# Layer 1 of a graph network on one core: the bias of the second weight as one product of twelve rows with 512 columns

## The chip, the cores and the metric

The kernel runs on one core of a Trainium2 chip, in one launch. The metric is the device time of that launch in microseconds (us). Engines are named as in the profile: PE (TensorE's products) and PEld (its weight loads), DVE (VectorE), ACT (ScalarE), POOL (GpSimd), SP (SyncE, here a queue of transfers); a "q" behind a name is that engine's DMA queue.

## The reference

`x` has 50,000 rows of 128 numbers, `src` and `dst` are 25,000 edges, sorted by `dst`. What is computed, cut to its core:

```python
def edge_conv(x, src, dst, W1, b1, W2, b2):
    x_i, x_j = x[dst], x[src]
    h = concatenate([x_i, x_j - x_i], axis=-1)
    m = leaky(h @ W1 + b1) @ W2 + b2
    return segment_sum(m, dst, num_segments=50000)

h = relu(layernorm(x))
h = leaky(layer_norm(edge_conv(h, src, dst, W1_0, b1_0, W2_0, b2_0), g0, b0))
h = leaky(layer_norm(edge_conv(h, src, dst, W1_1, b1_1, W2_1, b2_1), g1, b1))
return x + h
```

All tensors are float32. A node to which n edges lead gets its `b2` n times, so the sum over a node's edges contains the term n * b2. That term is what the change is about.

## The kernel before, in words

**Tiles and groups.** The edges lie in 196 tiles of 128; four tiles (K = 4) make a group, and a layer goes through 49 groups of 512 edge slots. Since the edges are sorted by `dst`, the edges of one node stand side by side. For each slot the kernel forms the sum over all edges of the same node that stand within 8 slots of it, by a product with a matrix of zeros and ones (`e_same`: do two slots have the same `dst`?). The count of such neighbours, n, stands for every slot in the tensor `counts` in DRAM (bf16); a group's 512 counts are loaded into `e_count`, one row for each of three parts.

**The bias in three parts.** `b2` is float32. It is cut into three bf16 parts, which lie in the three rows (PARTS = 3) of `bias_rows`; a product of the three equal rows of counts with these three rows gives n * b2 in nearly full precision. In layer 0 (line 913) the bias is the weight and the 512 counts of a group stream through in one product. In layer 1 (line 1005) it is the other way round: the counts of one tile (3 rows, 128 columns) are loaded as the weight, and the 128 columns of the bias stream through. So there are four such products for a group, one for each tile, each followed by the tile's product with the second weight `w2c` (line 1008, float32), which adds to the same 128 columns of the PSUM bank `b_e`. The order on PE is bias, weight, bias, weight, and so on, four times. "The block" below means these eight products of one group.

**Layer 1 as a pipeline.** Every engine has a program of its own, written out by hand as a loop over steps `s`; they meet at semaphores. In a step of layer 1, PE does the following, in this order: it spreads the line of `dst` numbers over the partitions (line 988); multiplies group `s` by the first weight (line 995); places one window of nodes (line 895, `place`: a product of a one-hot matrix with 112 rows read back from DRAM); does the block of group `s - 3` (lines 1005 and 1008); starts the next bank of sums with a product of zeros over 512 columns (line 915) and adds the same-node sums of group `s - 1` (line 903); and places a second window (line 895). The windows begin some steps later than the rest and go on after the last group; a window is 512 of the output's rows.

In the same step DVE normalizes an earlier group's block (line 859, out of `b_e`, which frees it), takes the leaky step of two windows (849), adds the gathered rows to the first product (870), takes its leaky step (875), compares `dst` numbers (743) and makes two one-hot matrices (728, 731). ACT squares the block's four tiles (703) and copies sums and windows out of PSUM (710, 611). POOL gathers the rows of group `s + 2` with four indirect transfers (576) and adds `x` to two finished windows (590). SP loads lines, counts (513) and windows (526); ACT's queue loads `x` (453) and stores rows and results (489, 468).

**Before layer 1.** A preamble of some 45 us reads and checks the edges and makes the constants and counts; SP writes the counts to DRAM at line 1052. Layer 0 then runs to about 600 us, with the same counts.

**What the change touches.** The shape of `counts` (line 58) and its write (1052); `e_count` and its loads (215, 513); the block on PE (1003 to 1009); the use of `e_count` in layer 0 (913); and the constants (1132 to 1137 on DVE, 536 on SP).

Of the kernel before, what the change touches and what calls it, by code (L numbers as in the profile page):

```python
# [6 lines left out]
BF16 = mybir.dt.bfloat16  # L7
# [5 lines left out]
P = 128  # L13
# [4 lines left out]
K = 4  # L18
# [5 lines left out]
RC = 3  # L24
# [3 lines left out]
PARTS = 3  # L28

def build(nc, x, src, dst, weights, out):
# [25 lines left out]
    dst_dram = nc.dram_tensor("dst_lines", [EDGE_TILES, WIDE], F32, kind="Internal").ap()  # L57
    count_dram = nc.dram_tensor("counts", [SLOTS], BF16, kind="Internal").ap()
    b_dram = nc.dram_tensor("b_rows", [SLOTS + P, D + 1], F32, kind="Internal").ap()
# [3 lines left out]
    with ExitStack() as ctx:  # L63
        def sb(name, shape, dt=F32):
            return ctx.enter_context(nc.sbuf_tensor(name, shape, dt))

        def sem(name):
            return ctx.enter_context(nc.semaphore(name))
# [42 lines left out]
        const_rows = sb("const_rows", [1, 2, D])  # L111
        LINE_OUT = 16 * 4
        line_counts = sb("line_counts", [LINES, 1])
# [51 lines left out]
        MASKS = 9  # L165
        CONSTS = 10
        COLS_MADE = 2
# [11 lines left out]
        ident_cast, shifts_made, runs_summed = sem("ident_cast"), sem("shifts_made"), sem("runs_summed")  # L179
        row_hand = sem("row_hand")  # L180
        vecs_spread, vecs_made, const_summed = sem("vecs_spread"), sem("vecs_made"), sem("const_summed")
# [32 lines left out]
        e_m = sb("e_m", [P, RM, K, D])  # L214
        e_count = sb("e_count", [PARTS, RC, COLS], BF16)
        e_line = sb("e_line", [P, RB, K, WIDE])
# [275 lines left out]
        def sp_fast(sp):  # L492
# [12 lines left out]
            def load_count(l, q):  # L505
                if q >= RC:
                    if l == 0:
                        sp.wait_ge(y_summed[0], max(q - RC, 1))
                    else:
                        sp.wait_ge(m_finished, q - RC + 1)  # L510
                elif l == 1:
                    sp.wait_ge(y_summed[0], GROUPS)
                sp.dma_start(e_count[:, q % RC, :], count_dram[q * COLS:(q + 1) * COLS].partition_broadcast(PARTS)).then_inc(count_in[q % RC], 16)

# [18 lines left out]
            for s in range(-2, STEPS[0] + 1):  # L533
                if s == 4:
                    sp.wait_ge(consts_made, 1)
                    sp.dma_start(w_win[W:W + 1, :, :, 0:D].rearrange("p w k d -> p (w k) d"), const_rows[0:1, 0, :].unsqueeze(1).to_broadcast([1, RW * K, D])).then_inc(const_out, 16)
                if active(s + LINE_AHEAD):
                    load_line(0, s + LINE_AHEAD)
                if active(s - 1):
                    load_count(0, s - 1)  # L540
                for w in windows(s - R0 - 5):
                    sp.wait_ge(nodes_made, w + 1)
                    store_nodes(sp, 0, w)
                if active(s - R0 - 2):
                    load_windows(0, s - R0 - 2)
                if active(s - R0):
                    store_rows(sp, 0, s - R0)
# [333 lines left out]
        def tensor_fast(pe):  # L881
# [17 lines left out]
            def sum_same(l, y, made):  # L899
# [9 lines left out]
                if l == 0:  # L909
                    if y == 0:  # L910
                        pe.wait_ge(consts_made, 1)
                    pe.wait_ge(count_in[y % RC], 16 * uses(y, RC))
                    nc.tensor.matmul(flat(b_y[y % 2]), bias_rows[:, 0, :], e_count[:, y % RC, :], start=True, stop=False)
                else:
                    nc.tensor.matmul(flat(b_y[y % 2]), zero_row[0:1, 0:P], zero_row[0:1, :], start=True, stop=False)  # L915
# [63 lines left out]
            for s in range(STEPS[1]):  # L979
# [19 lines left out]
                if active(t):  # L999
                    need(pe, rows_made[1], t)  # L1000
                    if t == 0:
                        pe.wait_ge(y_normed, GROUPS)
                    pe.wait_ge(count_in[t % RC], 16 * in_layer(1, t, RC, GROUPS))
                    for k in range(K):
                        nc.tensor.matmul(b_e[:, k, :], e_count[:, t % RC, k * P:k * P + P], bias_rows[:, 1, :], start=True, stop=False)  # L1005
                        if k == 0:
                            pe.wait_ge(yT_copied[1], t + 1)
                        last = nc.tensor.matmul(b_e[:, k, :], e_yT[:, k * P:k * P + P], w2c[:, :], start=False, stop=True)  # L1008
                    last.then_inc(m_finished, 1)
# [8 lines left out]
        def _(sp):  # L1018
# [32 lines left out]
            sp.wait_ge(counts_made, 1)  # L1051
            sp.dma_start(count_dram.rearrange("(p c) -> p c", c=ROW), run_counts[:, :]).then_inc(line_out, 16)
            sp.wait_ge(line_out, LINE_OUT)
# [72 lines left out]
        def _(dve):  # L1126
# [6 lines left out]
            nc.vector.memset(w_win[96:P, :, :, :], 0.0).then_inc(consts_set, 1)  # L1133
            nc.vector.memset(blank[:, :], -1.0).then_inc(consts_set, 1)
            nc.vector.memset(part_weights[:, :], 1.0).then_inc(consts_set, 1)
            dve.wait_ge(consts_set, 9)
            nc.vector.memset(part_weights[0:1, :], 256.0).then_inc(consts_set, 1)
# [148 lines left out]
```

## Time and profile before

| | |
|---|---|
| median of 3 runs | 1097.09 us (1095.47, 1097.09, 1108.49) |
| the profiled execution | 1108.52 us, span 1106.8 us |
| mean granted clock of PE in the span | 0.876 |
| PE busy | 946.9 us (86%) |
| DVE busy | 825.6 us (75%) |
| POOL busy | 745.0 us (67%) |
| ACT busy | 598.2 us (54%) |

A span is one profiled execution, seen from the first to the last instruction. "Busy" of PE is modelled: products are pipelined, and the gap between two that do not overlap is in part counted as busy, so PE's time is better read from the starts of its groups than from its busy time.
### The profile page before, as it was taken

How to read it: one execution, taken by the hardware profiler on the slowest of the kernel's cores; microseconds unless marked ns; L12 is line 12 of the kernel's file. 1: busy time of each engine (PE TensorE's matmuls, PEld its weight loads, DVE VectorE, ACT ScalarE, POOL GpSimd, SP SyncE). 2: the span in 40 equal slices, each digit the busy share in tenths (PEclk: the TensorE clock that was granted, in tenths of full speed). 3: DMA queues.
4: the chain of work that ended last, by engine and by line, in shares of the span. 5: the costliest groups of instructions: out<-in, count | busy, mean ns of one | idle time of the engine just before them, and what ended most of it. 6: DMA issues, size and time to landing. Idle time of an engine off the chain costs nothing.

```text
span 1106.8 us, 22238 instructions
## 1 busy us (share of the span) xinstructions
PE 946.9 (86%) x5903; PEld 765.1 (69%) x5903; DVE 825.6 (75%) x2329; ACT 598.2 (54%) x1632; POOL 745.0 (67%) x705
## 2 busy tenths in 40 slices
PE   1567879898898998899875499999999999999974
PEld 1355667776777777777675377788877878878763
DVE  6765777887878887887662134599979988999873
ACT  0245878887888888888872111343334333433431
POOL 4877777777777777777200275488878888888344
PEclk9977999999999999999996555698879969998865
DMA  1222568877788787778655424499979988998886
GB/s 36 79 72 75 139 163 206 213 189 202 193 205 208 211 197 204 210 197 206 160 136 143 112 63 104 118 260 243 253 204 264 251 226 231 266 252 240 230 235 177
DMA packets 336531, 204.03 MB, mean 184 GB/s; under 512 B 30729, under 2 KB 320724, under 8 KB 336404
## 3 DMA queue, kind: packets, MB, share of 16 engines
q1 hardware_dynamic: 188532, 99.85, 36.4%
q10 hardware_dynamic: 129056, 64.16, 20.1%
q0 software_dynamic: 18816, 38.57, 13.5%
q8 instruction: 49, 0.80, 0.3%
q14 instruction: 78, 0.64, 0.2%
HBM read 124.92 MB, written 77.52 MB: 183 GB/s over the span
## 4 chain that ended last, share of the span: by engine, by line
PE 29%; POOL 27%; issue 21%; DVE 9%; ACT 6%; DMA 5%; SPq 3%; DVEq 0%; POOLq 0%; ACTq 0%
POOL e_x L576 14%; POOL e_x L569 13%; PE psum L903 7%; PE psum L895 7%; PE psum L1008 6%; PE psum L995 3%; DMA b_rows<-e_rows 2%; PE psum L1005 2%; SPq L526 2%; DMA e_x<-in_x,src_cols 2%; DVE e_rows L859 1%; DVE e_same L743 1%; ACT e_n L626 1%; DVE e_hidT L870 1%; PE psum L915 1%
## 5 line engine op out<-in xcount | busy, mean ns | idle before, releaser
L576 POOL DMA_INDIRECT e_x<-h_rows,src_cols x196 | 215.6, 1100 | 153.8 <-DMA h_rows<-w_out 92.5
L895 PE MATMUL psum<-w_win,w_oh 113*128 113x128 f32 x1568 | 246.0, 308 | 31.0 <-ACT w_out L606 19.7
L895 PEld LDWEIGHTS psum<-w_win,w_oh 113*128 113x128 f32 x1568 | 226.2, 222 | 37.3 <-issue 29.9
L576 POOL DMA_INDIRECT e_x<-in_x,src_cols x196 | 202.9, 1035 | 59.7 <-issue 58.2
L569 POOL DMA_INDIRECT e_x<-in_x,dst_idx x196 | 193.7, 988 | 73.4 <-issue 58.5
L903 PE MATMUL psum<-e_same,e_m 128*128 128x136 f32 (+2 forms) x1168 | 192.0, 314 | 0.0
L903 PEld LDWEIGHTS psum<-e_same,e_m 128*128 128x128 f32 x1168 | 169.0, 219 | 25.0 <-issue 24.1
L611 ACT ACTIVATE e_v<-psum 128x512 f32<-128x512 f32 x98 | 58.6, 598 | 184.9 <-PE psum L895 153.4
L731 DVE TENSOR_TENSOR w_oh<-node_iota,w_rel 112x512 f32<-112x512 f32 x196 | 141.9, 724 | 6.7
L792 DVE BATCH_NORM_STATS2 n_stats<-e_x 128x6 f32<-128x128 f32 x392 | 80.7, 279 | 69.2 <-DMA e_x<-in_x,src_cols 67.9
L703 ACT ACTIVATE e_yn<-psum 128x128 f32<-128x128 f32 x196 | 51.6, 278 | 114.7 <-PE psum L1008 113.0
L1008 PE MATMUL psum<-w2c,e_yT 128*128 128x128 f32 x392 | 107.2, 360 | 0.0
L875 DVE SCALAR_TENSOR_TENSOR e_m<-e_hidT 128x512 f32<-128x512 f32 x49 | 93.8, 1915 | 1.7
L626 ACT ACTIVATE e_n<-e_x,n_shift,n_inv 128x128 f32<-128x128 f32 x196 | 80.5, 490 | 0.7 <-DVE n_shift L826 0.5
L606 ACT ACTIVATE w_out<-psum 128x512 f32<-128x512 f32 x98 | 58.3, 595 | 35.7 <-PE psum L895 16.1
L657 ACT ACTIVATE e_yn<-psum,n_shift,n_inv 128x128 f32<-128x128 f32 x196 | 73.7, 462 | 6.4 <-DVE n_shift L826 5.6
L1008 PEld LDWEIGHTS psum<-w2c,e_yT 128*128 128x128 f32 x392 | 65.8, 211 | 14.9
L728 DVE TENSOR_SCALAR w_rel<-w_win,group_neg 112x4 f32<-112x4 f32 x196 | 50.2, 256 | 29.6 <-DMA w_win<-b_rows 29.5
L962 PEld LDWEIGHTS psum<-w,e_h1T 128*128 128x128 f32 x392 | 52.3, 196 | 24.9 <-issue 19.6
L995 PE MATMUL psum<-w1d,e_h1T 128*128 128x128 f32 x392 | 66.8, 322 | 0.0
L995 PEld LDWEIGHTS psum<-w1d,e_h1T 128*128 128x128 f32 x392 | 56.4, 222 | 15.1 <-issue 15.1
L949 PE MATMUL psum<-ident,e_n 128*128 128x128 f32 x196 | 32.0, 288 | 38.8 <-ACT e_hT L636 38.8
(163 smaller groups left out, 1684.0 us busy)
## 6 DMA issues: line engine op xcount, KB each, us to landing
w_win<-b_rows SPq DMA_DIRECT2D x784, 56.4 KB
h_rows<-w_out SPq DMA_DIRECT2D x98, 256.0 KB
e_line<-dst_lines SPq DMA_DIRECT2D x49, 288.0 KB
b_rows<-e_rows SPq DMA_DIRECT2D x49, 258.0 KB
b_rows<-e_rows ACTq DMA_DIRECT2D x49, 258.0 KB
e_x<-in_x ACTq DMA_DIRECT2D x49, 256.0 KB, 4.1
out<-e_x ACTq DMA_DIRECT2D x49, 256.0 KB, 4.9
w_out<-in_x ACTq DMA_DIRECT2D x36, 256.0 KB, 3.6
```

Source lines behind the costliest of these rows:

```text
L569: pool.indirect_dma_start(e_x[:, slot, 0, k, :], None, table, bass.IndirectOffsetOnAxis(dst_idx[:, g * K + k:g * K + k + 1], 0)).then_inc( ...
L576: pool.indirect_dma_start(e_x[:, slot, 1, k, :], None, table, bass.IndirectOffsetOnAxis(src_cols[:, g * K + k:g * K + k + 1], 0)).then_inc ...
L611: nc.scalar.activation(e_v[:, w % 2, :], flat(b_p), ACT.Copy).then_inc(nodes_sloped, 1)
L626: last = nc.scalar.activation(e_n[:, 0, k, :], e_x[:, g1 % RX, 0, k, :], ACT.Identity, bias=n_shift[:, 4 + k:5 + k], scale=n_inv[:, 4 + k: ...
L657: last = nc.scalar.activation(e_yn[:, k, :], b_e[:, k, :], ACT.Identity, bias=n_shift[:, k:k + 1], scale=n_inv[:, k:k + 1])
L731: nc.vector.tensor_tensor(w_oh[0:W, w % RH, :, :], node_iota[0:W, :, :], w_rel[0:W, w % RW, :].unsqueeze(2).to_broadcast([W, K, P]), ALU.i ...
L792: of_x = nc.vector.bn_stats(n_stats[:, 4 + 4 * c + k, :], e_x[:, s % RX, c, k, :])
L875: nc.vector.scalar_tensor_tensor(e_m[:, s % RM, :, :], z_rows[:, :, :], SLOPE, z_rows[:, :, :], ALU.mult, ALU.max).then_inc(hid_made[1], 1)
L895: last = nc.tensor.matmul(b_p[:, j, :], w_oh[0:W + 1, w % RH, j, :], w_win[0:W + 1, w % RW, j, 0:D], start=True, stop=True)
L903: return nc.tensor.matmul(flat(b_y[bank % 2])[:, at:at + hi - lo], e_m[:, g % RM, k, :], e_same[:, g % RM, k, lo:hi], start=False, stop=stop)
L995: last = nc.tensor.matmul(b_h[:, k, :], e_h1T[:, s, k * P:k * P + P], w1d[1][:, :], start=True, stop=True)
L1008: last = nc.tensor.matmul(b_e[:, k, :], e_yT[:, k * P:k * P + P], w2c[:, :], start=False, stop=True)
```

## The change

In layer 1 the four bias products of a group become one. Its weight is a block of twelve rows and 128 columns, the counts of the group's four tiles, three equal rows for each; the moving operand is a constant block `b2_block` of twelve rows and 512 columns that holds the three parts of the bias for tile k in the rows 3k to 3k + 2 and in the columns of tile k, and zeros elsewhere. It writes the whole bank, and the four products with `w2c` then add to it, one behind the other. The wait for `yT_copied` stands behind the one bias product, as it stood behind the first of four.

For this the counts are written to DRAM three times, tile by tile (three transfers in place of one), a load of counts has twelve rows of 256 bytes in place of three of 1 KB (in layer 0 too, where the rows are put side by side again), `b2_block` is set to zero by DVE at the start, and four small transfers on SP fill it in layer 0's step 4. PE waits for them once, before the first block.

```diff
-    count_dram = nc.dram_tensor("counts", [SLOTS], BF16, kind="Internal").ap()
+    count_dram = nc.dram_tensor("counts", [EDGE_TILES, PARTS, P], BF16, kind="Internal").ap()
...
-        LINE_OUT = 16 * 4
+        LINE_OUT = 16 * (3 + PARTS)
...
-        CONSTS = 10
+        CONSTS = 11
...
-        e_count = sb("e_count", [PARTS, RC, COLS], BF16)
+        e_count = sb("e_count", [K * PARTS, RC, COLS], BF16)
+        b2_block = sb("b2_block", [K * PARTS, K, D], BF16)
...
-                sp.dma_start(e_count[:, q % RC, :], count_dram[q * COLS:(q + 1) * COLS].partition_broadcast(PARTS)).then_inc(count_in[q % RC], 16)
+                tiles = count_dram[q * K:(q + 1) * K, :, :]
+                if l == 0:
+                    sp.dma_start(e_count[0:PARTS, q % RC, :].rearrange("c (k i) -> c k i", k=K), tiles.rearrange("k c i -> c k i")).then_inc(count_in[q % RC], 16)
+                else:
+                    sp.dma_start(e_count[:, q % RC, 0:P], tiles.rearrange("k c i -> (k c) i")).then_inc(count_in[q % RC], 16)
...
                 if s == 4:
                     sp.wait_ge(consts_made, 1)
+                    for k in range(K):
+                        sp.dma_start(b2_block[k * PARTS:(k + 1) * PARTS, k, :], bias_rows[:, 1, :]).then_inc(block_out, 16)
...
-                    nc.tensor.matmul(flat(b_y[y % 2]), bias_rows[:, 0, :], e_count[:, y % RC, :], start=True, stop=False)
+                    nc.tensor.matmul(flat(b_y[y % 2]), bias_rows[:, 0, :], e_count[0:PARTS, y % RC, :], start=True, stop=False)
...
                     pe.wait_ge(count_in[t % RC], 16 * in_layer(1, t, RC, GROUPS))
-                    for k in range(K):
-                        nc.tensor.matmul(b_e[:, k, :], e_count[:, t % RC, k * P:k * P + P], bias_rows[:, 1, :], start=True, stop=False)
-                        if k == 0:
-                            pe.wait_ge(yT_copied[1], t + 1)
-                        last = nc.tensor.matmul(b_e[:, k, :], e_yT[:, k * P:k * P + P], w2c[:, :], start=False, stop=True)
+                    if t == 0:
+                        pe.wait_ge(block_out, 16 * K)
+                    nc.tensor.matmul(flat(b_e), e_count[:, t % RC, 0:P], b2_block[:, :, :].rearrange("p k d -> p (k d)"), start=True, stop=False)
+                    pe.wait_ge(yT_copied[1], t + 1)
+                    for k in range(K):
+                        last = nc.tensor.matmul(b_e[:, k, :], e_yT[:, k * P:k * P + P], w2c[:, :], start=False, stop=(k == K - 1))
                     last.then_inc(m_finished, 1)
...
-            sp.dma_start(count_dram.rearrange("(p c) -> p c", c=ROW), run_counts[:, :]).then_inc(line_out, 16)
+            for c in range(PARTS):
+                sp.dma_start(count_dram[:, c, :].rearrange("(p a) c -> p a c", a=2),
+                             run_counts[:, :].rearrange("p (a c) -> p a c", a=2)).then_inc(line_out, 16)
...
+            nc.vector.memset(b2_block[:, :, :], 0.0).then_inc(consts_set, 1)
             nc.vector.memset(part_weights[:, :], 1.0).then_inc(consts_set, 1)
-            dve.wait_ge(consts_set, 9)
+            dve.wait_ge(consts_set, 10)
```

## Rows read from the trace of the kernel before

**Rows 1.** The page: PE's busy time and granted clock in 40 equal slices, tenths.

```profile
PE   1567879898898998899875499999999999999974
...
PEclk9977999999999999999996555698879969998865
```

**Rows 2.** Windows of layer 1: stretch, length, busy PE, PEld, DVE, ACT, POOL, clock, DMA share, GB/s.

```profile
640.00:711.00 71.00, 71.00 (x268) 52.85 (x267) 27.80 (x69) 13.43 (x69) 38.24 (x40) 0.52 0.35 88
711.00:785.00 74.00, 74.00 (x473) 59.48 (x472) 70.36 (x137) 28.58 (x118) 63.25 (x54) 0.93 0.92 245
785.00:836.00 51.00, 50.45 (x283) 40.88 (x284) 43.16 (x88) 18.08 (x77) 40.90 (x35) 0.80 0.85 228
...
1037.00:1066.00 29.00, 25.76 (x123) 20.66 (x123) 21.03 (x41) 9.82 (x44) 10.38 (x8) 0.72 0.83 222
```

**Rows 3.** Timeline, PE in one step at full clock: start, length, line, operation, idle before.

```profile
749.64 1.16 PE L995 MATMUL psum<-w1d,e_h1T 128*128 128x128 f32 x8
...
750.64 1.06 PE L895 MATMUL psum<-w_win,w_oh 113*128 113x128 f32 x8
...
751.63 0.22 PE L1005 MATMUL psum<-bias_rows,e_count 3*128 3x128 bf16 x1
...
753.93 0.39 PE L915 MATMUL psum<-zero_row 1*128 1x512 bf16 x1
...
754.24 1.67 PE L903 MATMUL psum<-e_same,e_m 128*128 128x8 f32 x12
...
759.06 0.22 PE L1005 MATMUL psum<-bias_rows,e_count 3*128 3x128 bf16 x1
```

**Rows 4.** Timeline, PE in one early step of layer 1, at half clock.

```profile
682.97 3.09 PE L903 MATMUL psum<-e_same,e_m 128*128 128x8 f32 x12
...
686.58 2.08 PE L995 MATMUL psum<-w1d,e_h1T 128*128 128x128 f32 x8
688.58 0.28 PE L1005 MATMUL psum<-bias_rows,e_count 3*128 3x128 bf16 x1
...
692.34 0.60 PE L915 MATMUL psum<-zero_row 1*128 1x512 bf16 x1
692.88 3.09 PE L903 MATMUL psum<-e_same,e_m 128*128 128x8 f32 x12
```

**Rows 5.** Timeline, POOL and DVE's line 875 in one later step of layer 1.

```profile
776.06 2.50 POOL L590 TENSOR_TENSOR e_x<-e_n,e_x 128x512 f32<-128x512 f32 x2
...
776.47 2.65 DVE L875 SCALAR_TENSOR_TENSOR e_m<-e_hidT 128x512 f32<-128x512 f32 x1
...
783.08 1.17 POOL L576 DMA_INDIRECT e_x<-h_rows,src_cols  x1 [0.30 <-issue]
...
784.26 2.50 POOL L590 TENSOR_TENSOR e_x<-e_hT,e_x 128x512 f32<-128x512 f32 x2
```

**Rows 6.** Timeline of layer 1's early steps: the first block, and POOL.

```profile
648.96 0.28 PE L1005 MATMUL psum<-bias_rows,e_count 3*128 3x128 bf16 x1
...
689.65 1.27 POOL L576 DMA_INDIRECT e_x<-h_rows,src_cols  x1 [4.89 <-DVE e_hidT L870]
```

**Rows 7.** Timeline, DVE's line 875, first and last of six in a row.

```profile
792.87 2.65 DVE L875 SCALAR_TENSOR_TENSOR e_m<-e_hidT 128x512 f32<-128x512 f32 x1
...
837.89 2.65 DVE L875 SCALAR_TENSOR_TENSOR e_m<-e_hidT 128x512 f32<-128x512 f32 x1
```

**Rows 8.** Timeline, PE: the starts of the last four blocks, first and last.

```profile
1036.28 0.22 PE L1005 MATMUL psum<-bias_rows,e_count 3*128 3x128 bf16 x1
...
1061.55 0.28 PE L1005 MATMUL psum<-bias_rows,e_count 3*128 3x128 bf16 x1
```

**Rows 9.** Timeline of the start, and SP's loads of counts (issue: shortest/median/longest ns).

```profile
41.32 0.31 SPq L1052 DMA_DIRECT2D counts<-e_h1T  x1
...
64.14 0.75 DVE L748 TENSOR_TENSOR e_same<-e_line,dst_cols 128x576 f32<-128x576 f32 x1
...
L513 SPq DMA_DIRECT2D e_count<-counts x98: 249/324/1158, 46.5 to 1048.4; - x98
```

More of the change, by code:

```diff
@@ L179, in build @@
         ident_cast, shifts_made, runs_summed = sem("ident_cast"), sem("shifts_made"), sem("runs_summed")
-        row_hand = sem("row_hand")
+        row_hand, block_out = sem("row_hand"), sem("block_out")
         vecs_spread, vecs_made, const_summed = sem("vecs_spread"), sem("vecs_made"), sem("const_summed")
```

## The prediction, made before the changed kernel was run

> **What bounds the kernel now.** I read the page first, for the stage. Layer 1 is what comes after about 600 us, and there the clock row drops from 9s to a mixture of 5 to 9, while the row of PE's busy time goes up from 8s and 9s to 9s throughout [rows 1]. Layer 0 hardly changes, so all gain must come out of the 460 us of layer 1. Read next, the windows by stretch cut it into four [rows 2]. In each PE counts as busy for nearly the whole time, but the clock differs: 0.52 up to 711 us, 0.93 after it, 0.80 in the stretch from 785 to 836 us (a second one like it follows at 887 to 939), 0.72 near the end. "Busy all the time" is therefore no answer to what bounds a step; the starts of groups in the timeline are.
>
> At full clock PE needs 7.43 us from one block to the next (751.63 to 759.06) [rows 3]. But POOL's row of work, two additions of 2.50 us together and then four gathers (the last at 783.08 us), comes again after 8.20 us (776.06 to 784.26), with gaps of up to 0.30 us that wait for no engine [rows 5]. DVE is bound to the same 8.20 us: its line 875 takes 2.65 us beside POOL's additions. So in the settled part of layer 1 the step is **POOL's 8.20 us**, and PE has 0.8 us to spare, which its dips to half clock use up. PE is the bound in three places only:
> - From the first block at 649 us until about 711 us the clock is at its low level. A step takes 9.91 us (682.97 to 692.88 in line 903) [rows 4], and POOL waits 4.89 us in it for DVE's line 870, which waits for PE [rows 6].
> - In the two stretches of clock 0.80, five steps of line 875 take 45.02 us (792.87 to 837.89) [rows 7] where POOL's pace would give 5 x 8.20 = 41.0. The excess is 4.0 us in each.
> - After POOL's last gather four blocks remain, from 1036.28 us on [rows 8]. POOL is busy for 10.4 us of 29 there [rows 2], and PE's chain goes on.
>
> **The change, part by part.** *The block.* At full clock it lasts from the first product of line 1005 to that of line 915: 753.93 - 751.63 = 2.30 us [rows 3]. Its successor is one bf16 product of 512 columns and four float32 products in a row. Line 915 is such a bf16 product with one row, followed by float32: 754.24 - 753.93 = 0.31 us. Line 995 is four float32 products of the same shape in a row: 750.64 - 749.64 = 1.00 us. Sum 1.31 us, so **0.99 us less** a step. At half clock: the block 692.34 - 688.58 = 3.76 us; line 915 0.54 us (692.88 - 692.34); line 995 2.00 us (688.58 - 686.58) [rows 4]; sum 2.54, so **1.22 us less**. What goes is the change to and fro between bf16 and float32, four times for each group. The bounds: a tile of today's block takes 2.30 / 4 = 0.575 us, one of line 995 0.25 us, so a bias product with its two switches costs 0.325 us. If one product of 512 columns with its switches cost four times that, 1.3 us, nothing would be saved; if it cost no more than one of 128 columns, 3 x 0.325 = 0.98 us would be, which is what the rows of line 915 give too. I take 0.99 and 1.22, since lines 915 and 995 differ from the new products in nothing but the number of rows of the weight and the bank.
>
> The rule that speaks against this is in the Trainium skill, "TensorE: Matmul & The Clock Gate", Back-to-back issue gap: products cost their columns plus a small constant each. By its table, four of 128 columns take 536 cycles and one of 512 takes 518, an estimate of 8 ns saved a step at full clock, or no change of the total. The rows above show 0.575 us for a tile of today's block against 0.25 for one of line 995, so I do not go by it; it is a rival below.
>
> *Where it counts.* Early: six blocks at low clock (649 us, then each 9.91 us, the last at 700 us), 6 x 1.22 = **7.3 us**. POOL's wait of 4.89 us a step covers nothing that comes up: at 9.91 - 1.22 = 8.69 us it still waits. The settled steps: nothing, POOL's 8.20 us stands; PE's need falls to 7.43 - 0.99 = 6.44 us and it idles more. The two slow stretches: PE leads there for four blocks or more, worth 0.99 to 1.22 us each, 4.0 to 4.9 us; more than the 4.0 us of excess cannot be had, so 2 x 4.0 = **8.0 us**. Their lower bound is nothing (if the clock falls elsewhere instead). Behind the last gather: four blocks, 2 to 2.5 at full and the rest at half clock, some 4.3 us; the transfers there are 0.83 busy [rows 2] and the windows follow them, so I take **3 us**, between 0 and 4.3. What is late next is POOL throughout layer 1, and transfers at the end.
>
> *Counts, constants, waits.* Loads of counts have twelve small rows in place of three large ones. The issue on SP takes 0.32 us (median), 1.16 at most [rows 9]: between nothing and 0.84 us each. A count is asked for a step of SP ahead of its block, so 8.20 us cover it: 0. Uncovered, it would be at most 49 x 0.84 = 41 us in a layer. The write of counts is three transfers of 0.31 us in place of one (0.62 us more), at 41 us; what comes behind them on SP, the lines for DVE's 748, is first used at 64.14 us [rows 9]: 0. The four transfers into `b2_block` (1.3 us of SP, between 0.25 and 1.16 each) go out behind a wait that stood there already, some 580 us ahead of the first block: 0, and PE's new wait for them is met. They delay SP's next line by that 1.3 us, a step ahead of its use. DVE's memset of twelve rows is bounded by 0.75 us, the duration of its far larger line 748 [rows 9], and lies where DVE waits for the edges: 0. The wait for `yT_copied` keeps its place behind one bias product; behind it, as before, are the float32 products. `b_e` is freed by the same line 859.
>
> *Sum.* 7.3 + 8.0 + 3 = 18.3 us off the profiled execution's 1108.52, which gives 1090. That execution is like the slowest of the three runs and 11.4 us above the median. A run at the median may have less time at low clock, so fewer of these microseconds to give back: I take 17 off 1097.09, **1080 us**.
>
> **The rivals.** *The clock rises earlier (faster).* A denser block also means more products per microsecond in the early part, where the clock stays low from step to step. At full clock and without windows a PE step would be 7.43 less two groups of line 895 (0.99 each, 750.64 to 751.63) less 0.99: 4.5 us, and POOL's gathers, 8.20 - 2.50 = 5.70 us, lead. That is 3 us less than 8.69 for each of up to six steps; with three of them 9 us more, 1071. For it: the clock rises at 711, just when line 895 adds dense work. Against: its other gaps stay. Chance 0.15.
>
> *No gain (the block costs its columns, or the new product's twelve rows cost the switches anyway; also the case that the change removes no time at all).* By the mechanism "columns only" the steps stay at 9.91 and 7.43 us, so 1097; if only the early steps gain, 1097 - 7 = 1090. Together 1090 to 1097, middle 1092. For it: PE is hidden by POOL in all but 6 + 10 + 4 of 49 steps. Against: 0.575 against 0.25 us. Chance 0.18.
>
> *PE idles and its clock falls (slower).* In the settled steps PE's idle time grows from 0.8 to 1.8 us of 8.20. If the clock then falls for several steps at a time, a step at low clock is 9.91 + 2 x 2.00 (line 895's two groups, at line 995's price) - 1.22 = 12.7 us, 4.5 above POOL's pace. Four such steps more than now use up the 18 us; nine make it 2% slower, ten give 1097 - 17 + 45 = 1125. For it: the clock does dip in stretches where PE has hardly a gap (0.93 from 711 to 785 us, with PE busy for 74.00 of 74.00) and falls further at 785 to 836 us, where PE has 0.55 us of idle time [rows 2]. Against: in layer 0 PE is busy for 0.8 to 0.9 of a slice, and the clock row there holds 9s [rows 1]. The skill's same page, A second HAM failure mode: psum-queue depth-cycling, has short idle times between groups of products make the clock oscillate; by that, this rival wins; layer 0's slices, with gaps and no fall, do not agree. Chance 0.07.
>
> **The numbers.** Forecast 0.60: 1080, its own range 1074 to 1088. The range over the cases reaches into the first rival (half of it, to 1067) and through the second to 1096; left out are the lower half of the first, the last, and a little of the second: 0.18. Two per cent, about what can be told from no change, is 22 us: below 1075 is faster, above 1119 slower. Faster: the first rival, 0.15, and the lower edge of the forecast, 0.07. Slower: half of the last, 0.04. The rest is no change, 0.74.
>
> **What would show it.** Right: 1005 has 49 products; from it to line 915 1.3 us at full and 2.5 us at half clock; early steps of 8.7 us; settled steps still 8.20 us by POOL; the two stretches of clock 0.80 short or gone. Wrong: a block of 2.0 us or more; settled steps under 8 us (POOL was not the bound); long stretches at half clock after 711 us; PE waiting for counts.

## The result and the profile after

The changed kernel takes 1049.22 us (median of 1051.49, 1046.09, 1046.95 and 1071.24) against 1097.66 for the kernel before on the same chip (1108.49, 1095.47, 1097.09, 1098.24). The ratio is 0.9506, with an interval of 0.9448 to 0.9564. Ratios are taken without the runs that stand clear above the fastest, here 1071.24, so they are not the quotients of the medians (0.956 here); such runs turn out below to be the program's own, so a ratio tells the gain of its quicker executions. The forecast was 1080, the range 1067 to 1096: the sign was right, and the gain was nearly three times as large as forecast. In two later sets of runs the changed kernel stood at 1067.0 and 1060.85, ratios 0.9574 and 0.9632; what it spreads over is found below.

The profiled execution took 1051.49 us, with a span of 1049.8. Lines lie 7 to 8 further down than before in the part that matters (875 is now 882, 870 is 877, 859 is 866, 849 is 856, 743 is 750, 731 is 738, 903 is 910, 915 is 922, 1005 is 1013 for the bias and 1016 for the float32 products, 576 is 583, 590 is 597).

The page after, PE's busy time and granted clock in 40 slices, answers to [rows 1]:

```profile
PE   1577788898889898988998647998888888888864
...
PEclk9998899999999999999999855999999999999965
```

Before, the clock row of layer 1 was a mixture of 5 to 9 and PE's row held 9s. Now the clock row holds 9s, and PE's row has gone down to 8s. PE is less busy and runs faster. The windows after, to be held against [rows 2] (stretch, length, busy PE, PEld, DVE, ACT, POOL, clock, DMA share, GB/s):

```profile
656.00:696.00 40.00, 39.96 (x279) 31.89 (x278) 31.45 (x76) 16.39 (x82) 31.28 (x32) 1.00 0.77 184
696.00:987.00 291.00, 252.34 (x1815) 208.23 (x1816) 285.72 (x572) 112.55 (x499) 246.58 (x225) 1.00 1.03 267
987.00:1050.00 63.00, 37.43 (x186) 32.39 (x185) 44.51 (x73) 16.57 (x56) 27.01 (x20) 0.64 0.83 224
```

The clock stands at 1.00 from 656 us to 987 us. PE, busy for the whole of most stretches before, now idles for 38.7 of 291 us.

Where the time went is read best from the starts of DVE's line 875 (882 after), one for each of layer 1's 49 steps. The times are read from the two timelines:

| part of the span | before, us | after, us | difference |
|---|---|---|---|
| up to the first of the 49 | 633.37 | 638.12 | +4.8 |
| first to tenth, nine steps | 77.80 | 49.44 | -28.4 |
| tenth to last, 39 steps | 326.12 | 299.08 | -27.0 |
| behind the last | 69.5 | 63.2 | -6.4 |
| span | 1106.8 | 1049.8 | -57.0 |

The first row lay between 630.7 and 637.4 us in seven later profiles of the new block and between 632.9 and 638.7 in four with the old layout of counts or the old block, so it is spread between executions and not a price of the change. The 27.0 us consist of 6.3 that 39 steps of 8.20 us did not explain before (326.12 - 319.8: the two slow stretches of [rows 7], 4.0 us each, less some short steps at the two ends) and of 39 x 0.53 = 20.7 from **a settled step that fell from 8.20 to 7.66 us**. "Settled" are the steps from the tenth on, when the windows run as well; the nine before are the early ones.

PE after, in the timeline, from the first block on, and further down one settled step (start, length, line, operation, idle before); it answers to [rows 3] and [rows 4]:

```profile
653.70 0.60 PE L1013 MATMUL psum<-b_block,e_count 12*128 12x512 bf16 x1
654.23 2.00 PE L1016 MATMUL psum<-w2c,e_yT 128*128 128x128 f32 x8
656.16 0.38 PE L922 MATMUL psum<-zero_row 1*128 1x512 bf16 x1
...
659.51 0.38 PE L1013 MATMUL psum<-b_block,e_count 12*128 12x512 bf16 x1
659.83 1.16 PE L1016 MATMUL psum<-w2c,e_yT 128*128 128x128 f32 x8
660.92 0.39 PE L922 MATMUL psum<-zero_row 1*128 1x512 bf16 x1
...
774.59 0.40 PE L995 MATMUL psum<-e_line,part_weights 2*128 2x288 bf16 x2 [0.49 <-DVE e_same L750]
...
777.48 0.39 PE L1013 MATMUL psum<-b_block,e_count 12*128 12x512 bf16 x1 [0.51 <-DVE e_rows L866]
```

The block takes 660.92 - 659.51 = 1.41 us at full clock (1.31 forecast, 2.30 before). The clock rises with the first block, at 656 us, where it rose at 708.5 before. In the settled step PE now waits for DVE twice, 1.00 us together. Now the other side, POOL and two lines of DVE in that step, which answers to [rows 5]:

```profile
771.38 1.24 POOL L583 DMA_INDIRECT e_x<-h_rows,src_cols  x1 [0.16 <-issue]
772.92 0.94 POOL L583 DMA_INDIRECT e_x<-h_rows,src_cols  x1 [0.30 <-issue]
773.02 0.69 DVE L882 SCALAR_TENSOR_TENSOR e_m<-e_hidT 128x512 f32<-128x512 f32 x1
774.17 0.94 POOL L583 DMA_INDIRECT e_x<-h_rows,src_cols  x1 [0.30 <-issue]
775.42 0.94 POOL L583 DMA_INDIRECT e_x<-h_rows,src_cols  x1 [0.30 <-issue]
776.37 1.28 POOL L597 TENSOR_TENSOR w_out<-e_hT,w_out 128x512 f32<-128x512 f32 x1
777.34 2.69 DVE L856 SCALAR_TENSOR_TENSOR e_n<-e_v 128x512 f32<-128x512 f32 x2
777.59 1.28 POOL L597 TENSOR_TENSOR e_zs<-e_hT,e_zs 128x512 f32<-128x512 f32 x1
779.03 1.24 POOL L583 DMA_INDIRECT e_x<-h_rows,src_cols  x1 [0.16 <-issue]
```

POOL is still the bound: its row has no wait but issue gaps of 0.16 and 0.30 us. Yet it repeats after 779.03 - 771.38 = 7.65 us. Its two additions take what they took; the four gathers take 1.24 + 0.94 + 0.94 + 0.94 = 4.06 us. Line 882 takes 0.69 us here where 875 took 2.65, because it no longer meets the additions; line 856 meets them instead (2.69 us for two). DVE has little to spare beside it: it is busy for 285.72 of the 291 us above.

### The profile page after: what moved, and what is told of

It reads as the page before. It is cut to its first block, busy times and chain, and to the rows that moved or that the text cites. A ratio compares the mean times of both kernels' runs of the same rounds, so it can differ in the third digit from the quotient of the medians.

```text
span 1049.8 us, 21951 instructions
## 1 busy us (share of the span) xinstructions
PE 848.6 (81%) x5756; PEld 691.8 (66%) x5756; DVE 816.5 (78%) x2330; ACT 591.7 (56%) x1632; POOL 727.7 (69%) x705
## 4 chain that ended last, share of the span: by engine, by line
POOL 32%; DVE 23%; issue 21%; PE 8%; DMA 7%; ACT 4%; SPq 3%; DVEq 0%; ACTq 0%; POOLq 0%
POOL e_x L583 18%; POOL e_x L576 14%; DVE e_hT L856 5%; DVE e_n L856 5%; PE psum L902 3%; DVE e_same L750 3%; DMA e_x<-in_x,src_cols 3%; DVE e_rows L866 3%; DVE e_hidT L877 2%; SPq L531 2%; DMA b_rows<-e_rows 2%; DVE w_rel L735 1%; DMA h_rows<-w_out 1%; ACT e_n L633 1%; DVE n_stats L799 1%
## 5 line engine op out<-in xcount | busy, mean ns | idle before, releaser
L583 POOL DMA_INDIRECT e_x<-h_rows,src_cols x196 | 197.4, 1007 | 148.0 <-DMA h_rows<-w_out 93.9
L902 PE MATMUL psum<-w_win,w_oh 113*128 113x128 f32 x1568 | 227.0, 291 | 36.0 <-ACT w_out L613 21.7
L902 PEld LDWEIGHTS psum<-w_win,w_oh 113*128 113x128 f32 x1568 | 206.9, 205 | 42.2 <-issue 31.5
L910 PE MATMUL psum<-e_same,e_m 128*128 128x136 f32 (+2 forms) x1168 | 169.7, 290 | 0.0
L910 PEld LDWEIGHTS psum<-e_same,e_m 128*128 128x128 f32 x1168 | 149.3, 197 | 23.2 <-issue 21.2
L942 PE MATMUL psum<-w,e_hidT 128*128 128x128 f32 x392 | 56.3, 290 | 10.7 <-DVE e_hidT L847 10.7
L856 DVE SCALAR_TENSOR_TENSOR e_n<-e_v 128x512 f32<-128x512 f32 x50 | 59.3, 1222 | 3.9 <-ACT e_v L618 3.9
L942 PEld LDWEIGHTS psum<-w,e_hidT 128*128 128x128 f32 x392 | 50.7, 202 | 15.9 <-issue 10.5
L1002 PE MATMUL psum<-w1d,e_h1T 128*128 128x128 f32 x392 | 60.4, 300 | 0.0
L678 ACT ACTIVATE e_v<-psum,high_b,vec_col 128x512 f32<-128x512 f32 x49 | 38.1, 777 | 39.5 <-PE psum L977 38.7
```

The costliest lines, as they stand in the source:

```text
L583: pool.indirect_dma_start(e_x[:, slot, 1, k, :], None, table, bass.IndirectOffsetOnAxis(src_cols[:, g * K + k:g * K + k + 1], 0)).then_inc ...
L856: nc.vector.scalar_tensor_tensor(t_ring[w % RT], p_all, SLOPE, p_all, ALU.mult, ALU.max).then_inc(nodes_made, 1)
L902: last = nc.tensor.matmul(b_p[:, j, :], w_oh[0:W + 1, w % RH, j, :], w_win[0:W + 1, w % RW, j, 0:D], start=True, stop=True)
L910: return nc.tensor.matmul(flat(b_y[bank % 2])[:, at:at + hi - lo], e_m[:, g % RM, k, :], e_same[:, g % RM, k, lo:hi], start=False, stop=stop)
L942: last = nc.tensor.matmul(b_m[:, k, :], e_hidT[:, k * P:k * P + P], w2[0][:, :], start=True, stop=True)
L1002: last = nc.tensor.matmul(b_h[:, k, :], e_h1T[:, s, k * P:k * P + P], w1d[1][:, :], start=True, stop=True)
```

## The experiments

Two questions had to be settled: what makes the block dear, and why POOL's step became shorter. All kernels but those marked "before +" are the changed one with an edit.

**Before + order alone.** Four bias products of 128 columns stay, but all four come first.

```
-    matmul(b_e[:, k, :], counts of k, bias, start=True)      # inside the loop over k
-    if k == 0: wait yT_copied
-    matmul(b_e[:, k, :], e_yT of k, w2c, start=False, stop=True)
+    for k: matmul(b_e[:, k, :], counts of k, bias, start=(k == 0))
+    wait yT_copied
+    for k: matmul(b_e[:, k, :], e_yT of k, w2c, start=False, stop=(k == K - 1))
```

> The kernel before with its order changed alone: the four bias products of 128 columns of a group stand ahead of the four float32 products, in place of one ahead of each. Theory 'switches': what the change saves is the going to and fro between bf16 and float32, so the block falls from 2.30 to about 1.4 us at full clock, the clock rises at the first block as in the changed kernel, the settled step is 7.66 us, and the time is 1045 to 1055 us. Rival 'fewer products': four products cost what they did, the block stays over 2 us, and the time stays within 1085 to 1100 us.

Measured: 1072.14 us (1051.09 to 1082.25), ratio 0.9789, 0.9666 to 0.9912 (the medians give 0.969); of four runs only one lay in the expected 1045 to 1055. PE in the timeline, the block, in that run:

```profile
800.58 0.39 PE L1005 MATMUL psum<-bias_rows,e_count 3*128 3x128 bf16 x4 [0.51 <-DVE e_rows L859]
800.90 1.16 PE L1008 MATMUL psum<-w2c,e_yT 128*128 128x128 f32 x8
801.99 0.39 PE L915 MATMUL psum<-zero_row 1*128 1x512 bf16 x1
```

The block takes 801.99 - 800.58 = 1.41 us, the same as with one product: four products of 128 columns in a row cost what one of 512 costs. In this profile the clock stood at 1.00 from 655 us and the settled step was 7.66 us, as with the change. The times spread too much to set the two equal, so both ran again beside each other.

> The kernel before with only the order changed: four bias products of 128 columns first, then the four float32 products. Theory (the alternation of bf16 and float32 is the whole cost, and the number of bias products counts for nothing): block 1.41 us at full clock as with the change, steps of 7.66 or 8.05 us, and a set of times over the same span as the changed kernel's, 1046 to 1075, with a median within 1% of its median on the same chip. Rival (one product of 512 columns saves something of its own, or the transfers help): median 10 us or more above that of the changed kernel.

> The changed kernel once more, beside the order alone on the same chip. Theory: 1046 to 1075 from run to run, by two things that a run shows: whether the clock rises at the first block of layer 1 (step 4.75 us) or only near 690 us (8.69 us), and whether the settled step is 7.66, 8.05 or 8.20 us; the same set as the order alone. Rival: it is 10 us or more below the order alone.

Measured: order alone 1065.69 us (1046.23 to 1078.11), ratio 0.9558, 0.9475 to 0.9641; the change 1060.85 (1052.17 to 1078.3), ratio 0.9632, 0.9573 to 0.9691. The intervals overlap and neither direction shows. Over all sets the order alone has a median of 1068.2 us in 10 runs, the change 1060.9 in 14: the order alone brings nearly all that the change brings, and up to some 7 us for the single product are neither shown nor excluded. In both profiles the early steps fell to 4.76 us after one of 8.7, and the settled step was 8.05 us.

**Switching put back.** One bf16 product of one row of zeros ahead of the second, third and fourth float32 product: the kernel switches as often as before, with one row in place of three.

```
+    if k: matmul(b_e[:, k, :], zero_row, zero_row, start=False, stop=False)
     matmul(b_e[:, k, :], e_yT of k, w2c, ...)
```

> The changed kernel with one bf16 product of zeros (one row, 128 columns, added to the bank) put ahead of the second, third and fourth float32 product, so that the types alternate again as before. Theory 'switches': the block goes back to about 2.3 us, the long stretches at half clock come back, and the time is 1085 to 1105 us. Rival 'fewer products' (what counts is the rows and the reloading of counts and bias): the block stays under 1.7 us and the time at 1045 to 1060 us.

Measured: 1104.95 us (eight runs from 1097.34 to 1108.84, and two of 1192.51 and 1326.93 at mean clocks of 0.811 and 0.712, which nothing here explains), ratio 1.0031, 0.9980 to 1.0081: the whole gain is gone. PE's block and two windows:

```profile
812.07 0.38 PE L1013 MATMUL psum<-b_block,e_count 12*128 12x512 bf16 x1
812.38 0.49 PE L1018 MATMUL psum<-w2c,e_yT 128*128 128x128 f32 x2
812.80 0.23 PE L1017 MATMUL psum<-zero_row 1*128 1x128 bf16 x1
812.96 0.49 PE L1018 MATMUL psum<-w2c,e_yT 128*128 128x128 f32 x2
...
814.53 0.39 PE L922 MATMUL psum<-zero_row 1*128 1x512 bf16 x1
```

```profile
649.00:704.00 55.00, 55.00 (x193) 39.04 (x194) 21.02 (x54) 10.29 (x56) 32.11 (x33) 0.50 0.39 96
711.00:1000.00 289.00, 289.00 (x1769) 230.97 (x1768) 278.69 (x521) 108.22 (x454) 246.74 (x209) 0.91 0.92 245
```

The block is back at 814.53 - 812.07 = 2.46 us, each switched tile at 812.96 - 812.38 = 0.58; the clock stays low up to 704 us, and PE is busy for 289 of 289 us. Where POOL leads the settled step is 8.20 us, with gathers of 4.62 us; in others PE's dips to half clock stretch it to as much as 10.28, and the mean is 8.30. The cost is the alternation between the two types, not the products.

**Transfers alone.** The changed kernel's layout of counts, loads and constants, with the old block.

```
-    if l == 0: load counts as three rows; else: as twelve
+    if l < 2: load counts as three rows
     ... the old loop over k, reading e_count[0:PARTS]
```

> The changed kernel with the old block put back: counts are written three times and loaded in twelve small rows in both layers, the twelve-row constant is made, but layer 1 does its four bias products of 128 columns, alternating with the float32 products. Theory: the transfers and constants cost nothing that can be measured, so the time is that of the kernel before within 1% (ratio 0.99 to 1.01), with 9.9 us early and 8.2 us settled steps. Rival 'the new layout of the counts takes part in the gain or costs something': a ratio outside 0.98 to 1.02.

Measured: 1107.62 us, ratio 1.0001, 0.9895 to 1.0106. The transfers and the constants cost nothing that a run shows, to within 1%. POOL's settled step here is that of the kernel before, and shows all four gathers:

```profile
770.59 1.24 POOL L583 DMA_INDIRECT e_x<-h_rows,src_cols  x1 [0.16 <-issue]
772.14 1.27 POOL L583 DMA_INDIRECT e_x<-h_rows,src_cols  x1 [0.30 <-issue]
773.71 0.94 POOL L583 DMA_INDIRECT e_x<-h_rows,src_cols  x1 [0.30 <-issue]
774.96 1.16 POOL L583 DMA_INDIRECT e_x<-h_rows,src_cols  x1 [0.30 <-issue]
776.14 2.50 POOL L597 TENSOR_TENSOR e_x<-e_n,e_x 128x512 f32<-128x512 f32 x2
778.79 1.24 POOL L583 DMA_INDIRECT e_x<-h_rows,src_cols  x1 [0.16 <-issue]
```

The gathers sum to 4.61 us, and 778.79 - 770.59 = 8.20. The rest of the step is 8.20 - 4.61 = 3.59 us, and with 7.65 - 4.06 the same 3.59 comes out of the changed kernel. **The step is 3.59 us and the sum of four gathers.**

**Clock early, by other means.** Sixteen float32 products into an idle bank ahead of step 3, on the kernel before and on the changed one.

```
+    if s == 3:
+        wait rows_made
+        for i in range(16): matmul(b_f[:, i % K, :], w1[1][:, 1, :], w2c, start=True, stop=True)
```

> The kernel before with 16 float32 products of 128 columns into an unused bank put in front of layer 1's step 3, once. Theory 'the early part is the clock': the clock rises there at about 655 us in place of 711, the six early steps fall from 9.9 to 5.5 to 6.5 us, and the time falls by 10 to 25 us after the 7 us that the products cost; the settled step stays 8.20 us with the same dips, since the block is the old one. Rival 'the early clock needs the dense block in each step': the clock falls back at once and the time is 0 to 7 us longer.

Measured on the kernel before: 1094.68 us (ten runs from 1078.57 to 1110.67), ratio 0.9866, 0.9779 to 0.9953. Windows:

```profile
645.00:677.00 32.00, 32.00 (x210) 24.68 (x210) 18.46 (x46) 8.67 (x49) 24.38 (x26) 1.00 0.43 108
677.00:711.00 34.00, 34.00 (x202) 27.39 (x201) 26.30 (x56) 12.22 (x56) 27.35 (x26) 0.85 0.77 203
```

The clock rises at once and early steps take 5.65 us, but it falls again from 677 us on, the settled step stays at 8.20 us, and the long falls later on are still there. By the medians (1106.92 without the burst) an early clock is worth some 12 us, the burst's own time included; the rest of the gain needs the new order of the block.

> The changed kernel with 16 float32 products into an unused bank put in front of layer 1's step 3, once. Theory 'the clock's rise decides': the clock rises there at about 655 us in every run; the early steps are 4.8 us; DVE is then ahead of POOL when the additions begin, so the settled step is 7.66 us; all runs lie at 1045 to 1060 us, without the runs of 1070 us and more that the changed kernel has. Rival 'the settled step falls into 7.66, 8.05 or 8.20 us by chance': the runs spread over 1045 to 1075 us as before.

Measured on the changed kernel: 1050.16 us (1047.29 to 1070.87), ratio 0.9508, 0.9428 to 0.9588. The early steps take 4.75 us in the profile, but one run of four lay above the expected 1060 us, so an early clock does not settle the step, and the rival stands. That run is the profiled one: its settled step was 8.05 us; from 775 to 792 us the clock fell (0.51 in the mean), one step of line 882 took 11.17 us, and behind it the step was 8.20 to the end. A window and POOL behind the fall:

```profile
792.00:1000.00 208.00, 172.52 (x1248) 142.74 (x1247) 204.45 (x382) 80.24 (x338) 175.71 (x148) 1.00 0.94 254
```

```profile
884.78 1.24 POOL L583 DMA_INDIRECT e_x<-h_rows,src_cols  x1 [0.16 <-issue]
886.33 1.27 POOL L583 DMA_INDIRECT e_x<-h_rows,src_cols  x1 [0.30 <-issue]
887.90 0.94 POOL L583 DMA_INDIRECT e_x<-h_rows,src_cols  x1 [0.30 <-issue]
889.15 1.16 POOL L583 DMA_INDIRECT e_x<-h_rows,src_cols  x1 [0.30 <-issue]
```

With the new block, and the clock at 1.00 throughout, the gathers are those of the old step. So 8.20 is neither the old block nor a slow clock: it is a way in which POOL and DVE meet.

**What lengthens a gather.** For the 196 gathers of layer 1 in the kernel before, the trace tells which DVE line ran when the gather began. The means (lines met by three gathers or fewer left out):

```
DVE line at the start       gathers   mean us
none                           46      0.94
859 (reads PSUM)               38      0.94
849 (SBUF only)                29      1.16
875 (SBUF only)                39      1.24
731 (SBUF only)                38      1.28
```

Lines 870 and 743, which read PSUM, have 0.94 for 3 gathers each; in the first experiment they have 0.94 for 41 and 43. There 38 gathers also begin beside line 728, which reads one tensor and a scalar for each row, and they have 0.94 too. So a gather takes 0.94 us, or up to half as much again if it begins beside a DVE line whose two inputs both lie in SBUF (849 and 875 read one tile as both). The Trainium skill, "GPSIMD Engine Reference", Key points, has GpSimd and VectorE contend for SBUF interfaces when DVE's instruction has two SBUF inputs; the trace agrees, at 0.94 against 1.16 to 1.28 us. This is read from the records; no run took away one meeting alone.

POOL's additions lengthen a DVE line in turn, and which line they meet goes with the step. In the settled stretches of all twelve profiles with the additions on POOL it is line 875 (882 after) where the step is 8.20 us, 849 (856) where it is 7.66, and 728 (735) where it is 8.05; that small line then takes 2.04 us in place of 0.22, though it reads one tensor and a scalar for each row. The three step lengths are three ways in which POOL's row and DVE's lie against each other; below, each is called a form.

**Holding an engine to choose the form.** In one run of the changed kernel PE was held at step 14 by 40 such products; in another POOL was held at step 10 by 16 memsets in a chain (4.16 us).

```
+    pe:   if s == 14: for i in range(40): matmul(b_f[:, i % K, :], w1[1][:, 1, :], w2c, start=True, stop=True)
+    pool: if s == 10: for i in range(16): memset(hold_out, 0).then_inc(pool_held, 1); wait_ge(pool_held, i + 1)
```

> The changed kernel with 40 float32 products into an unused bank put in front of layer 1's step 14, once: PE is held for about 9 us at full clock, and DVE and POOL with it. Theory 'phase': behind the hold POOL starts its gathers together with DVE, meets DVE's lines between SBUF tiles in three of four gathers as in the kernel before, and the settled step is 8.20 us from there to the end: 33 steps of 0.54 us, 18 us, and up to 9 us for the hold, so 1065 to 1080 us, with the clock at 1.00. Rival 'the settled step follows from PE's shorter block and its clock': the step returns to 7.66 us behind the hold, and the time is 1050 to 1060 us.

Measured: 1086.15 us (1065.94 to 1093.26). In the profile the clock stayed low up to 705 us, with early steps of 8.69 us, the forecast's own number. Then came steps of 8.20 us with the new block at a clock of 0.99, and after the hold 8.05, with gathers of 1.44 + 0.94 + 1.14 + 0.94 = 4.46. The 8.20 expected and the rival's 7.66 both missed; 3.59 + 4.46 is 8.05 again.

> The changed kernel with POOL held once, in layer 1's step 10, between its gathers and its additions, by 16 memsets of a spare tile that wait for each other (some 5 us). POOL is then late against DVE when its first additions come. Theory 'phase': the settled step is whatever the meetings of gathers with DVE make it; with POOL late, additions fall beside DVE's line 856 rather than 882, only the first gather is lengthened, and the step is 7.66 us whether the clock rose early or late. Runs with an early rise 1045 to 1055 us, with a late one 1055 to 1065. Rival 'the step follows the clock at the time when the windows begin': late rises still give 8.05 or 8.20 us and runs of 1065 to 1080.

Measured: 1069.45 us (1054.1 to 1077.8). After the hold the steps were 8.27 to 8.20 us; a few steps on the clock fell once, one step took 11.27 us, one 8.66, and from there to the end they were 7.66. Neither hold set the form as expected. But in these two profiles, as in that of the burst, the form changed inside one execution, right behind a step that was drawn out, with the block the same on both sides: the block alone does not choose it.

**The changed kernel again**, to see its spread.

> The changed kernel itself, beside the others on the same chip. Theory 'phase and clock': each run has one of a few forms. Where the clock rises at the first block (some 655 us), early steps are 4.8 us and settled ones 7.66, and the run takes 1045 to 1055 us; where it rises with the windows (some 705 us), early steps are 8.7 us and settled ones 8.20, and it takes 1070 to 1085 us. Rival 'one form, with noise': all runs within 1045 to 1060 us.

Measured: 1067.0 us (1049.42 to 1073.5), ratio 0.9574, 0.9438 to 0.9710; the rival, all runs under 1060, falls, and 1063.52 lies in neither range of the theory. The profiled execution was the longest. PE at its first block, POOL later on, and DVE's line 735 beside the additions and away from them:

```profile
663.09 0.60 PE L1013 MATMUL psum<-b_block,e_count 12*128 12x512 bf16 x1
663.62 2.08 PE L1016 MATMUL psum<-w2c,e_yT 128*128 128x128 f32 x8
665.63 0.60 PE L922 MATMUL psum<-zero_row 1*128 1x512 bf16 x1
```

```profile
828.86 1.44 POOL L583 DMA_INDIRECT e_x<-h_rows,src_cols  x1 [0.16 <-issue]
830.61 0.94 POOL L583 DMA_INDIRECT e_x<-h_rows,src_cols  x1 [0.31 <-issue]
831.86 1.13 POOL L583 DMA_INDIRECT e_x<-h_rows,src_cols  x1 [0.30 <-issue]
833.29 0.95 POOL L583 DMA_INDIRECT e_x<-h_rows,src_cols  x1 [0.30 <-issue]
834.26 2.50 POOL L597 TENSOR_TENSOR e_x<-e_hT,e_x 128x512 f32<-128x512 f32 x2
836.92 1.44 POOL L583 DMA_INDIRECT e_x<-h_rows,src_cols  x1 [0.16 <-issue]
...
829.38 0.22 DVE L735 TENSOR_SCALAR w_rel<-w_win,group_neg 112x4 f32<-112x4 f32 x1
...
834.75 2.04 DVE L735 TENSOR_SCALAR w_rel<-w_win,group_neg 112x4 f32<-112x4 f32 x1
```

The block takes 665.63 - 663.09 = 2.54 us at half clock, exactly the forecast, and the early steps 8.69 us until the clock rises at 691. The settled step is 836.92 - 828.86 = 8.06, and not the 8.20 expected behind a late rise. So one program has executions that differ by 22 us: nine early steps in 66.9 against 49.4 us, 39 settled steps in 311.9 against 299.1, and 7.4 us back from an earlier start. The third profile of the changed kernel, the one of the set beside the order alone (1065.6 us), has nearly the early steps of the first (52.5 us for nine) and settled steps of 8.05, 313.1 us for 39, so the form by itself makes 14 us.

**POOL relieved.** If POOL is the bound, moving its two additions to DVE should shorten the step. DVE does them behind line 856.

```
-    pool: for w in windows(s - R1 - 5): wait; tensor_tensor(x_ring, t_ring, x_ring, add)
+    dve:  for w in windows(u): wait; tensor_tensor(x_ring, t_ring, x_ring, add)     # behind line 856
```

> The changed kernel with the additions of x to the finished windows done by DVE, behind its leaky step, in place of POOL, which then has gathers alone. Theory 'POOL's row of work and its meetings with DVE set the settled step': POOL needs four gathers of 0.94 us and gaps, some 5 to 6 us, DVE 7.66 less its 2 us of waiting for POOL plus two additions of 0.69, some 7.0 us, which becomes the step: 38 steps of 0.6 us less than the changed kernel, 1020 to 1035 us where the clock rises early. Rival 'the transfers, busy for all of a settled step, set it': the step stays at 7.5 to 7.7 us and the time at 1045 to 1055 us.

Measured: 1040.15 us (1035.18 to 1045.99), ratio 0.9428, 0.9351 to 0.9505. POOL, and a window of the settled part:

```profile
806.10 1.27 POOL L583 DMA_INDIRECT e_x<-h_rows,src_cols  x1 [1.86 <-DVE e_hidT L877]
...
813.54 1.27 POOL L583 DMA_INDIRECT e_x<-h_rows,src_cols  x1 [1.86 <-DVE e_hidT L877]
```

```profile
700.00:960.00 260.00, 232.57 (x1677) 192.15 (x1677) 255.16 (x595) 108.42 (x455) 160.76 (x140) 1.00 1.05 276
```

The step is 813.54 - 806.10 = 7.44 us, and DVE is the bound: 255 of 260 us busy, with POOL waiting 1.86 us a step. Relieving POOL shortens the step, as its row without a wait had it, but by 0.22 us and not by the 0.6 expected, and the time stays above the expected 1035: DVE, busy for most of the step before, takes over. The transfers were not the bound: with a DMA share of 1.03 at 7.66 us, 1.05 is still to be had. With the burst at step 3 as well:

> The changed kernel with the additions on DVE (as in the kernel with additions on DVE) and the 16 products ahead of step 3. Theory: with POOL off the bound there is one form of the settled step, 7.44 us by DVE, and the burst raises the clock early in most runs; 1030 to 1045 us, median not above that of additions on DVE alone by more than 5 us. Rival: the burst costs its 7 us and brings nothing, since the clock rose early without it: 1040 to 1050.

Measured: 1038.66 us (1036.17 to 1040.71), ratio 0.9411, 0.9358 to 0.9464. It has early steps of 4.75 and settled ones of 7.44 us, and is the fastest version, though no run tells it from the one without the burst. Its runs lie within 4.5 us, those without the burst within 10.8, those of the changed kernel within some 25 in each set; both profiles with DVE as the bound show the same 7.44.

## Why the prediction was wrong

- **The price of the block: right.** 1.41 us against 1.31 at full clock, 2.54 against 2.54 at half. That the switches are paid for, and not the columns, is shown by putting the switches back (2.46 us) and by the order alone (1.41 us). The second rival, "columns only", falls. The rule behind it (the Trainium skill, "TensorE: Matmul & The Clock Gate", Back-to-back issue gap: for a product by itself, columns and a small constant) does not price this block, at 0.58 against 0.25 us a tile.
- **The failed step: "The settled steps: nothing, POOL's 8.20 us stands".** POOL does lead, but its row is no constant. It is 3.59 us and four gathers, each 0.94 us or up to 1.44 by what DVE does when it begins. In the kernel before, the first, second and fourth gather began beside DVE's lines with two inputs in SBUF, and line 875 met the additions. With the new block DVE's lines lay otherwise against POOL's row, and the gathers went from 4.61 to 4.06 or 4.46 us. That is 39 x 0.53 = 20.7 us in the first profile and 39 x 0.15 = 6 us in the third. That the shorter block moved them is argued, not shown: three profiles with the new block have stretches of 8.20 us. I had the 1.17 us gather in [rows 5] and the 2.65 us of line 875 before me, and did not ask why the one was not the shortest, or why the other took so much longer than the 0.69 us that its like takes in the early steps.
- **The early steps: a case that I had, with too small a chance.** With the clock low they take the forecast's 8.69 us, seen in three profiles. But in the first profile the clock rose at the first block, and the nine steps gave 28.4 us in place of 7.3: 21.1 more than forecast, as much as the settled steps (in the third profile 18.0, against 6). That is the first rival (chance 0.15), and its step was mis-sized: POOL does not lead it. PE is busy for 39.96 of the 40 us from 656 us on, and its step is 4.76 us (I had 4.5); POOL's four gathers take 5.0 us, unlengthened, and not 5.70, and POOL was far enough ahead not to hold these few steps up. Of eight profiles with the new order and nothing put ahead of the early steps, the clock rose within two blocks in five and at 687 to 705 us in three.
- **The slow stretches: right; the tail: open.** The two stretches, 8.0 us, are gone in the first profile, though in the changed kernel's profile with the burst a fall of 17 us came back. Behind the last step the gain was 6.4, above the bound of 4.3 that I had set; but other profiles with the old block have 64.9 and 65.9 us there in place of 69.5, so part of it is spread between executions.
- **Counts, constants and waits at nothing: right** to within 1%, by the experiment with the transfers alone.
- **The slower rival: wrong in the first profile, harmless in the others.** PE idles for 38.7 of 291 us at a clock of 1.00, so here short idle times between products did not lower it. In the 8.05 form the clock was 0.93 in the mean, and POOL's step hid that.

What stays open is what chooses among 7.66, 8.05 and 8.20 us in an execution. All three occur with the new block, and only 8.20 occurred with the old one (the kernel before, with and without the burst, and the transfers alone) and with the switches put back. What a step's length is made of is shown; the choice is not.

## What to carry to other kernels

Put products of one type in a row: each bf16 product between float32 products cost 0.33 us of PE here (0.58 - 0.25), whether its weight had three rows or one. When an engine is called the bound, split its step into instructions and ask of each that is longer than its fastest instance what it meets; when another engine changes, that meeting can shift and the bound itself with it. Before relying on a clock that is low in one execution, allow for its rising once the work gets denser, and give such a case a real chance.

## What the runs showed of the hardware

- A bf16 product between float32 products costs more than its columns: 0.58 us for a tile with a switch each way, against 0.25 for a float32 tile in a row and 0.31 for a bf16 product of 512 columns ahead of them.
- An indirect gather of POOL takes 0.94 us, and 1.14 to 1.44 in the mean if it begins beside a DVE line whose two inputs lie in SBUF. The other way round, DVE's line 875 takes 0.69 us alone and 2.65 beside POOL's two additions, and a line of 0.22 us with a single input tensor takes 2.04 beside them.
- The granted clock stayed at its higher level for 331 us, in 291 of which PE idled about 1 us in each 7.66, and it stood at 0.91 in the mean over 289 us in which PE had no idle time at all but switched types.
